# Two changes at the ends of a two-stage graph network kernel: the first index load divided, and the third layer of the last two blocks started from x1 plus bias

**Trace summary.** The page is one execution under the profiler, slowest core; times in us unless marked ns, Lnnn a source line. Parts: engine busy times, 40 slices in busy tenths (PEclk is TensorE's granted clock), DMA queues, the critical chain, the costliest instruction groups (busy, mean ns, idle before and its releaser), DMA issues.

```text
span 1131.9 us, 21235 instructions
## 1 busy us (share of the span) xinstructions
PE 1079.9 (95%) x5297; PEld 893.0 (79%) x5297; DVE 987.4 (87%) x2795; ACT 687.3 (61%) x1677; POOL 802.4 (71%) x840
## 2 busy tenths in 40 slices
PE   6899999999999999999899999999999999999996
PEld 4788777777777777777677888888888888888875
DVE  6999999999999999999987888888888888888865
ACT  4577777787777777667644455445545554554453
POOL 7777777777777777777677777777777777777610
PEclk9999999999999999999999999999999999999998
DMA  8457767767766656667877777777777777777620
GB/s 236 139 157 203 204 191 204 207 189 204 207 192 185 180 169 178 189 176 206 279 210 218 209 218 212 218 220 219 209 217 224 211 213 222 222 210 216 204 74 12
DMA packets 106088, 222.13 MB, mean 196 GB/s; under 512 B 20003, under 2 KB 57369, under 8 KB 106010
## 3 DMA queue, kind: packets, MB, share of 16 engines
q0 software_dynamic: 53408, 164.16, 50.8%
q1 hardware_dynamic: 52602, 57.11, 16.1%
HBM read 203.96 MB, written 17.23 MB: 195 GB/s over the span
## 4 chain that ended last, share of the span: by engine, by line
PE 65%; DVE 12%; POOL 9%; issue 8%; DMA 4%; ACT 1%; POOLq 0%; DVEq 0%; ACTq 0%
PE ps_z L1405 28%; POOL raw L990 8%; PE ps_e L1128 7%; PE ps_s L1349 6%; PE ps_y L1405 6%; PE ps_sum L1133 4%; PE ps_sum L1135 4%; DVE msg L2182 4%; PE ps_tr L1474 3%; DVE msg L2188 3%; DVE oh L225 3%; DMA raw<-in_x,src_all 3%; PE ps_w L1228 2%; PE ps_y L1354 1%; POOL grow L1051 1%
## 5 line engine op out<-in xcount | busy, mean ns | idle before, releaser
L1051 POOL DMA_INDIRECT grow<-table_dram,src_all x401 | 389.0, 970 | 144.1 <-issue 118.2
L990 POOL DMA_INDIRECT raw<-in_x,src_all x399 | 378.6, 949 | 121.5 <-issue 102.7
L1405 PE MATMUL ps_z<-w_high,a 128*128 128x512 f32 x784 | 252.4, 393 | 0.5 <-DVE a L2545 0.5
L1128 PE MATMUL ps_e<-we,attr 65*128 65x256 f32 x832 | 225.0, 392 | 14.4 <-DVE msg L2188 12.8
L1133 PE MATMUL ps_sum<-msg,oh 128*128 128x512 f32 x464 | 227.6, 491 | 7.4 <-DVE msg L2188 6.6
L1677 ACT ACTIVATE msg<-raw,w_sb 128x256 fp32r<-128x256 f32 x416 | 193.5, 499 | 53.9 <-DMA raw<-in_x,src_all 45.9
L225 DVE TENSOR_SCALAR oh<-lane,rel 128x128 fp32r<-128x128 f32 x871 | 211.6, 302 | 16.7 <-DMA raw<-in_x,src_all 16.6
L1128 PEld LDWEIGHTS ps_e<-we,attr 65*128 65x128 f32 x832 | 152.8, 193 | 57.3 <-issue 34.3
L2182 DVE SCALAR_TENSOR_TENSOR msg<-raw,w_sb,msg 128x256 fp32r<-128x256 f32 x416 | 182.0, 474 | 8.7 <-ACT msg L1680 8.3
L1135 PE MATMUL ps_sum<-msg,oh 128*128 128x512 f32 x464 | 184.0, 397 | 0.0
L1908 ACT ACTIVATE aF<-ps_tr,be,g 128x128 f32<-128x128 f32 x392 | 149.6, 464 | 37.9 <-PE ps_tr L1474 35.7
(11 more groups left out here) (189 smaller groups left out, 1559.5 us busy)
## 6 DMA issues: line engine op xcount, KB each, us to landing
attr<-in_attrT SPq DMA_DIRECT2D x50, 192.0 KB, 4.0
raw<-in_x,src_all POOLq DMA_INDIRECT x416, 3.1
grow<-table_dram,src_all POOLq DMA_INDIRECT x401, 3.8
w_raw<-in_m_w SPq DMA_DIRECT2D x48, 128.0 KB, 3.7
table_dram<-table SPq DMA_DIRECT2D x23, 256.0 KB, 2.8
attr<-in_attrT SPq DMA_DIRECT2D x24, 160.0 KB, 4.2
xs<-in_x SPq DMA_DIRECT2D x24, 128.0 KB
xTb<-in_xT SPq DMA_DIRECT2D x24, 128.0 KB, 2.6
```

The costliest lines, as they stand in the source:

```text
L990: pool.indirect_dma_start(out=raw[:, j, :], out_offset=None, in_=x, in_offset=bass.IndirectOffsetOnAxis(ap=src_all[:, q * TILES + j:q * TI ...
L1051: pool.indirect_dma_start(out=grow[:, j, :].bitcast(F32), out_offset=None, in_=table_dram, in_offset=bass.IndirectOffsetOnAxis(ap=src_all[ ...
L1128: mm = pe.matmul(ps_e[k % 3][:, (j - j0) * D:(j - j0 + 1) * D], attr[:, j * P:(j + 1) * P], we1[:, :], start=True, stop=True)
L1405: mm = pe.matmul(acc, left[a], right[b], start=False, stop=stop and a == 1, skip_group_check=True)
```

**Old kernel.**

| | before |
|---|---|
| median of 3 runs | 1132.28 us (1132.07 to 1135.72) |
| profiled execution | 1133.75 us, span 1131.9 us |
| busy PE / PEld / DVE / ACT / POOL | 1079.9 / 893.0 / 987.4 / 687.3 / 802.4 us |
| granted TensorE clock, mean | 0.994 |
| PE busy in 0 to 10, 10 to 20 us | 0.19, 9.26 us |
| PE busy in 500 to 560 us | 53.77 us |
| PE busy in 1100 to 1118, 1118 to 1132 us | 17.50, 4.02 us |
| DVE busy in 1100 to 1118, 1118 to 1132 us | 9.05, 9.01 us |

**Task.**

```python
# x (3125, 256); 53125 edges (src, dst), sorted by dst; edge_attr_64 (53125, 64)
# first network
neighbor = segment_sum(edge_weight[:, None] * x[src], dst)
o = x @ W1.T + b1 + (neighbor + neighbor * x) @ W2.T + b2
o = leaky_relu(o, 0.2)
x = ln(x + o / max(norm(o), 1e-12))                  # x1 below
# second network
e = relu(ea @ ee_w1 + ee_b1) @ ee_w2 + ee_b2         # one row an edge
h = (1 + eps) * x + segment_sum(x[src] + e, dst)
h = relu(ln(h @ w1 + b1) * g1 + be1)                 # 256 -> 1024
h = relu(ln(h @ w2 + b2) * g2 + be2)                 # 1024 -> 1024
y = h @ w3 + b3                                      # 1024 -> 256, the third layer
v = x + relu(ln(x + y) * bn_g + bn_b)
out = ln(v)
```

**Change tried.** The source indices are loaded in two transfers: the 17 columns of the first block first, with a semaphore of their own on which GpSimd's first gathers wait, and the other 408 columns after the first load of edge attributes. For blocks 23 and 24, the third layer's bank is no longer opened by ScalarE with the bias: VectorE writes x1 plus bias into it (`base_y`), for block 24 into `ps_s` in place of `ps_y`. `finish1_based` then takes the statistics and the difference straight from the bank, without the add of x1 into `t`. `last_split(3)` stands ahead of the second statistics of block 23.

```diff
--- before.py
+++ after.py
@@ -402,7 +402,8 @@
 
             consts = ma("consts")
             edges_in = ma("edges_in")
-            src_in, weight_in, we1_in = ma("src_in"), ma("weight_in"), ma("we1_in")
+            first_src_in, src_in = ma("first_src_in"), ma("src_in")
+            weight_in, we1_in = ma("weight_in"), ma("we1_in")
             idx_ready = [ma(f"idx_ready{c}") for c in range(3)]
             attr_in = [ma(f"attr_in{c}") for c in range(3)]
             gathered = [ma(f"gathered{j}") for j in range(TILES)]
@@ -598,6 +599,7 @@
             prep2 = m2("prep2")
             z_open = [[m2(f"z_open{n}_{half}") for half in range(2)] for n in range(2)]
             y_open = m2("y_open")
+            y_based = m2("y_based")
             banks_written = m2("banks_written")
             rebased = m2("rebased")
             last_high = m2("last_high")
@@ -696,12 +698,13 @@
                 sp.dma_start(attr[0:ED, j * P:(j + m) * P],
                              attrT[:, bass.ds((n * TILES + j) * P, m * P)]).then_inc(attr_in[c], 16)
 
-            sp.dma_start(src_all[:, :], src).then_inc(src_in, 16)
+            sp.dma_start(src_all[:, 0:TILES], src[:, 0:TILES]).then_inc(first_src_in, 16)
             sp.dma_start(dst_i[:, :, :].rearrange("p b j -> p (b j)"), dst).then_inc(edges_in, 16)
             sp.dma_start(w_sb[:, :], weight).then_inc(weight_in, 16)
             sp.dma_start(we1[0:ED, :], ee_w1).then_inc(we1_in, 16)
             sp.dma_start(we1[ED:ED + 1, :], ee_b1row).then_inc(we1_in, 16)
             load_attr(0, 0)
+            sp.dma_start(src_all[:, TILES:BLOCKS * TILES], src[:, TILES:BLOCKS * TILES]).then_inc(src_in, 16)
             sp.dma_start(ident[:, :], ident_in).then_inc(consts, 16)
             sp.dma_start(b0_raw[:, 0, :], bias01).then_inc(consts, 16)
             sp.dma_start(b0_raw[:, 1, :], bias02).then_inc(consts, 16)
@@ -948,7 +951,7 @@
 
             pool.iota(base[:, :], [[P, BLOCKS], [0, TILES]], base=0, channel_multiplier=0,
                       allow_small_or_imprecise_dtypes=True).then_inc(pool_ready, 1)
-            pool.wait_ge(src_in, 16)
+            pool.wait_ge(first_src_in, 16)
 
             def stage_idx(n, c):
 
@@ -975,6 +978,7 @@
                     in_offset=bass.IndirectOffsetOnAxis(ap=src_all[:, j:j + 1], axis=0),
                     engine_sem=issued,
                 ).then_inc(gathered[j], 16)
+            pool.wait_ge(src_in, 16)
             pool.wait_ge(level_ready, 1)
             lvl = pool.value_load(level[0:1, 0:1])
 
@@ -1449,7 +1453,10 @@
 
                 def layer3(b, half):
                     if half == 0:
-                        pe.wait_ge(y_open, b + 1)
+                        if isinstance(b, int) and b == LAST - 1:
+                            pe.wait_ge(y_based, 1)
+                        else:
+                            pe.wait_ge(y_open, b + 1)
                     pe.wait_ge(a_ready[1], 2 * b + half + 1)
                     for k in range(half * KH // 2, (half + 1) * KH // 2):
                         mm = three(ps_y[:, 0:D], [a_of(1, b)[:, a, k, :] for a in range(2)],
@@ -1588,11 +1595,11 @@
                     layer3(LAST - 1, 1)
                     for half in range(2):
                         turn_z(path, 1, LAST, half, (1, LAST - 1))
-                    pe.wait_ge(y_open, BLOCKS)
+                    pe.wait_ge(y_based, 2)
                     for quarter in range(4):
                         pe.wait_ge(a_ready[1], 2 * LAST + quarter + 1)
                         for k in range(2 * quarter, 2 * quarter + 2):
-                            mm = three(ps_y[:, 0:D], [a2[:, a, k, :] for a in range(2)],
+                            mm = three(ps_s[:, 0:D], [a2[:, a, k, :] for a in range(2)],
                                        [w[:, k, :] for w in (w3_high, w3_low)], k == KH - 1)
                     mm.then_inc(y_done, 1)
 
@@ -2007,7 +2014,6 @@
 
                 def last_blocks():
                     h_high(LAST)
-                    open_y(LAST - 1)
                     finish_std(LAST - 2, 0)
                     finish_std(LAST - 2, 1)
                     deviation(0, LAST)
@@ -2022,7 +2028,6 @@
                     relu(1, LAST - 1, 1)
                     deviation(1, LAST)
                     normalize(1, LAST, (1, LAST - 1))
-                    open_y(LAST)
                     last_relu()
                     finish_std(LAST - 1, 1)
                     finish_std(LAST, 0)
@@ -2580,6 +2585,27 @@
                     dve.scalar_tensor_tensor(t[:, :], t[:, :], fm[:, 0:1], bng[:, :], ALU.subtract, ALU.mult)\
                        .then_inc(fin, 1)
 
+                def base_y(b):
+
+                    if b == LAST - 1:
+                        dve.wait_ge(bias_in[2], 16)
+                        dve.wait_ge(x1_in, 16 * LAST)
+                        bank = ps_y
+                    else:
+                        dve.wait_ge(x1_last_in, 16)
+                        bank = ps_s
+                    dve.tensor_tensor(bank[:, 0:D], x1_of(b)[:, :], bias_12[:, H:H + D], ALU.add).then_inc(y_based, 1)
+
+                def finish1_based(b):
+
+                    bank = ps_s if b == LAST else ps_y
+                    dve.wait_ge(y_done, b + 1)
+                    dve.bn_stats(fs[:, :], bank[:, 0:D]).then_inc(fin, 2)
+                    aggregate(fm[:, 0:2], fs[:, :], fin, FIN * b + 2)
+                    dve.wait_ge(fin, FIN * b + 3)
+                    dve.scalar_tensor_tensor(t[:, :], bank[:, 0:D], fm[:, 0:1], bng[:, :], ALU.subtract, ALU.mult)\
+                       .then_inc(fin, 1)
+
                 def finish2(b, first=5, end=10):
 
                     if first == 5:
@@ -2587,8 +2613,9 @@
                         step(b, 5, dve.reciprocal(fm[:, 6:7], fm[:, 2:3]))
                         step(b, 6, dve.scalar_tensor_tensor(v[:, :], t[:, :], fm[:, 6:7], bnb[:, :], ALU.mult,
                                                             ALU.add))
+                    if end >= 8 and first <= 7:
+                        step(b, 7, dve.scalar_tensor_tensor(v[:, :], v[:, :], 0.0, x1_of(b)[:, :], ALU.max, ALU.add))
                     if end == 10:
-                        step(b, 7, dve.scalar_tensor_tensor(v[:, :], v[:, :], 0.0, x1_of(b)[:, :], ALU.max, ALU.add))
                         step(b, 8, dve.bn_stats(fs[:, :], v[:, :]))
                         aggregate(fm[:, 4:6], fs[:, :], fin, FIN * b + 8)
 
@@ -2681,27 +2708,30 @@
                     stats(0, LAST, 1)
                     scalars(0, LAST)
                     normalize(0, LAST, (1, LAST - 2))
+                    base_y(LAST - 1)
                     split(0, LAST, 0)
                     stats(1, LAST - 1, 1)
                     aggregate(mv[1][:, 0:2], bs[1][:, :, :], ln[1], LN * (LAST - 1) + 2)
                     split(0, LAST, 1)
                     norm_scalars(1, LAST - 1)
                     normalize(1, LAST - 1, (0, LAST))
+                    base_y(LAST)
                     stats(1, LAST, 0)
                     split(1, LAST - 1, 0)
                     split(1, LAST - 1, 1)
                     stats(1, LAST, 1)
                     scalars(1, LAST)
                     normalize(1, LAST, (1, LAST - 1))
-                    finish1(LAST - 1)
+                    finish1_based(LAST - 1)
                     last_split(0)
                     last_split(1)
                     finish2(LAST - 1, 5, 7)
                     last_split(2)
-                    finish2(LAST - 1, 7, 10)
+                    finish2(LAST - 1, 7, 8)
                     last_split(3)
+                    finish2(LAST - 1, 8, 10)
                     finish3(LAST - 1)
-                    finish1(LAST)
+                    finish1_based(LAST)
                     finish2(LAST)
                     finish3(LAST)
```

**Estimate beforehand.** The prediction took TensorE to bound most of the kernel, busy 1079.9 of 1131.9 us. From 1132.28 us it took 0.4 for the beginning and 0.85 for the tail, giving 1131.0 us, range 1129.6 to 1132.5.

**After the run.** New time over old: 0.9982, so close to no change.

| | before | after |
|---|---|---|
| median of 22 runs of each | 1134.58 us | 1132.07 us |
| ratio, 95% interval | | 0.9982 (0.9974 to 0.9990) |
| profiled execution, span | 1131.9 us | 1129.4 us |
| mean granted clock, profiled execution | 0.994 | 0.996 |
| PE / DVE / ACT / POOL busy | 1079.9 / 987.4 / 687.3 / 802.4 | 1077.9 / 986.7 / 685.6 / 802.8 us |

The kernel became faster by 0.18%, 2.0 us (0.0018 x 1134.58), between 1.1 and 2.9 us. The two medians differ by 2.5 us, and so do the spans of the two profiled executions. One run of the kernel before among the experiments, of 2178.02 us, is in a slow state and left out of their ratios.

A forecast was written before the change was run, and what follows sets the result against it.

The forecast's parts named there:

- TensorE bounds most of the kernel: Whole kernel: TensorE busy 1079.9 of 1131.9 us, and the change leaves that body alone, acting only at the two ends.
- Of the sooner start only 0.4 us are carried, since the chain goes through a gather that took 6.78 us with the DMA engines full: Beginning: of 0.7 us estimated off the index landing, 0.4 us counted; no bytes saved at the gather issued at 10.15.
- The index load lands 0.7 us sooner: Beginning: the first index transfer shrinks from 217 KB to 9 KB, estimated to land 0.7 us before the former 2.71 us.
- The tail gives 0.85 us: End of the kernel: the last block's statistics start at 1123.95 us, not at 1124.80, a gain of 0.85 us.
- Half of what the sooner split gains is handed back to the queue of VectorE: Last blocks: TensorE done by 1123.25 us, but VectorE busy with block 23 until 1123.91, so about half the gain is lost.
- The two new adds cost nothing: Before the last blocks' splits: the adds into the banks fall where VectorE stood idle, 3.05 us before block 24's split.
- The deferred indices disturb the crowded beginning by more than 2 us: Rival, first 20 us: 208 KB sent later and one more SyncE issue delay constants and gathers, giving 1133.2 us; slower: 0.03.
- A change within 0.3%: Verdict on the whole kernel's time: within 0.3% given 0.92, faster by over 0.3% (3.4 us) 0.05, slower 0.03.
- The head term: Beginning of the kernel: the part of the sum for the sooner index landing and first gather, carried as 0.4 us.

**Why the prediction was right at the end of the kernel and wrong at its beginning.**

**The main cause.** Of the measured 2.0 us (ratio 0.9982, 0.9974 to 0.9990) the larger part is the first gather, which starts at 2.70 us instead of 3.75, because it waits for an index load of 8.5 KB in place of 212.5 KB. The first stage runs at the pace of GpSimd's gathers, one each 1.25 us, so it carries this to its end. With the divided index load alone the ratio was 0.9986 (0.9974 to 0.9999), 1.6 us, and 1.06 us (0.55 to 1.57) is my estimate at the same mean granted clock. With the first gather held back to 7.86 us in the changed kernel, all else equal, the ratio rose to 1.0022 (1.0010 to 1.0033), 4.5 us for 5.16 us of delay. The other part is the tail, the stretch from the last second-layer statistics to the start of the last output row: 0.85 to 0.87 us less in every trace with the changed last blocks and the sooner split. The two make 1.9 us; whether the clock, which differs from run to run, has a share in the 2.0 stays open.

**"TensorE bounds most of the kernel": wrong for the first stage.** It rested on busy time, 1079.9 of 1131.9 us. It fits the second stage, where TensorE was busy 516.18 of the 520 us from 560 to 1080. In the first stage TensorE is 96% and VectorE 95% busy, GpSimd 76%, and yet GpSimd sets the pace: one gather each 1.25 us (0.95 us of instruction and 0.30 us of issue, which isn't counted as busy), 80 in every 100 us, and in seven of the eight kernels traced no idle time over 0.32 us before any gather but the first. The Trainium skill, "Perfetto Trace Analysis", section "Identifying the Most-Contended Engine", says that matmul busy time is a poor measure of how close TensorE is to its limit, because pipelined matmuls look smaller. No run here tests that reason, but the busiest engine by this measure wasn't the one that set the pace. The same section takes occupancy as a fair measure for GpSimd; here the measurement differs, as 76% was all that the queue could hold.

**"Of the sooner start only 0.4 us are carried, since the chain goes through a gather that took 6.78 us with the DMA engines full": wrong, and this is the step of the sum that failed.** A long landing sits beside the queue's pace, not in it: GpSimd goes on issuing. The chain of the changed kernel still has such a wait, 6.10 us, and the gain went past it: gather 31 started 1.40 us sooner, gather 200 1.41, and the tail 1.33. Of the 1.40, 1.05 are the first gather's, and some 0.3 are fewer or shorter long gathers among the first 30 in that one trace. So the term, forecast as 0.4 us, was the whole 1.05 us of the first gather; by the runs it was 1.6 us (0.1 to 3.0), or the 1.06 us at the same clock. In a trace with the divided load alone gather 200 was only 0.13 us sooner, and in one of the changed kernel with the last split put back it was 1.04 us later: both lie among the traces with a longer stretch at the 1.2 GHz level, which lost 0.8 to 1.4 us there, whatever their start.

**"The index load lands 0.7 us sooner": too small.** It landed 1.05 us sooner (1.66 us against 2.71); over the three traces that load it whole and the three whose first gather needs only the small one issued first, the first gather starts at 3.68 and 2.77 us, 0.9 us apart. The 0.7 was an estimate from the loads around it, which took 2.8 us or more; all of them were large or stood behind others. Issued third, the same small transfer took 2.56 us.

**"The tail gives 0.85 us": right in its sum.** It was 13.80 us before and 12.95 after. Its parts were a little off. The add taken out was to bring the splits 0.45 us sooner, and brought the first of them 0.22: the bank was read 0.06 us later into the tail, and ScalarE's first activations came 0.15 us too late for VectorE. Block 23's second statistics so came 0.16 us later than worked out. The hand-over from block 23's output row to the next statistics took 0.33 us from start to start instead of the assumed 0.45, and the two nearly cancel, which is luck. With the last split put back the tail was 13.16 us, with the sooner split alone 13.64: the bank opened with x1 gives 0.64 us by itself, the split 0.16 to 0.21.

**"Half of what the sooner split gains is handed back to the queue of VectorE": right in kind, too small in size.** With the sooner split alone TensorE ended 0.62 us sooner and the last output came 0.16 us sooner; on top of the changed bank 0.61 us of TensorE gave 0.21. Two thirds or more are handed back.

**"The two new adds cost nothing": right.** They started at 1096.80 and 1103.95 us, in idle time of VectorE that shrank from 3.05 to 2.71 and from 3.85 to 3.51 us.

**"The deferred indices disturb the crowded beginning by more than 2 us": didn't happen.** With the whole change the gathers were sooner from the first to the last.

**The sum and the verdict.** 1.28 us were forecast and 2.0 measured. A change within 0.3% was given 0.92, and it is within 0.3%; but it isn't "no change", which the forecast range, up to 1132.5 us from 1132.28, left open: the interval of the ratio ends at 0.9990. The head term at its measured 1.05 us would have made the sum 1.9 us. The 1132.28 us were the median of 3 runs; over 22 runs it was 1134.58.

**What to carry to other kernels.**

Look for the engine whose start-to-start distance never changes and that waits for nobody, not only for the busiest one: 80 gathers in each 100 us was a full queue at 76% busy, and what delayed its first instruction was paid at the end. What a shorter pace of the gathers would bring was not tried; TensorE at 96% and VectorE at 95% leave little room behind it. Give such a queue its first operand by the smallest transfer there is, and issue that first. At the end of a kernel, count the queue of the engine that takes the result before moving its producer forward: a result of TensorE 0.6 us sooner was worth 0.16 to 0.21 us, while the add taken out of VectorE's queue, with the bank opened by x1, was worth 0.64.

**What the runs showed of the hardware.**

- A gather of 128 rows of 1 KB costs GpSimd 0.95 us and 0.30 us of issue, with little change over hundreds of them; of the first 70, 9 to 19 take 1.0 us or more, up to 1.35, and once 1.68.
- An 8.5 KB load issued first landed in 1.7 to 1.8 us (four kernels), a 212.5 KB load in its place in 2.5 to 2.7 (three kernels), and the 8.5 KB load issued third in 2.56.
- TensorE idled 3.1 to 4.1 us at the border of the first two blocks, until 45.0 us with the whole change and 46.4 us before it. Its granted clock then fell towards 0.50, the 1.2 GHz level, for a stretch that differed from trace to trace: in 47 to 51 us the mean was 0.57 before the change, 0.79 after it and 0.50 with the divided load alone. The Trainium skill, "TensorE: Matmul & The Clock Gate", section "Part 1: The HAM clock gate (the "warmup" mystery)", calls the number of slow matmuls at the start of a kernel variable from run to run of the same kernel. The fall here is in mid-kernel, and the traces are of different kernels with the same work there; the stretch at the lower clock varies in them too. Over whole executions of the kernel before, those with a mean clock of 0.995 took 1131.0 to 1132.6 us and those with 0.988 took 1137.3 and 1137.7 us: a spread larger than the whole effect.
- The long gathers came together with the longer stretch at the lower clock (8 to 12 among gathers 31 to 70, against 4). Why a gather takes longer then was not tried and stays open.
